# A two-pass graph attention layer with feed-forward: second-block transposes behind a third value chunk, value weights split ahead of centring, last group's transposes respread

### Which function is being tuned?

```python
n2e_mask = incidence_matrix.transpose(0, 2, 1)
edge_features = _attn(eq, nk, nv, n2e_mask)                      # eq, nk, nv: projections of x
edge_features = _ln(edge_features + pe, norm1_g, norm1_b)
node_updates = _attn(nq, ek, ev, incidence_matrix)               # nq from x; ek, ev from edge_features
node_features = _ln(pe + node_updates, norm2_g, norm2_b)
h = jax.nn.gelu(_lin(node_features, ffn_w1, ffn_b1), approximate=False)
out = _ln(node_features + _lin(h, ffn_w2, ffn_b2), norm3_g, norm3_b)
x = _layernorm(x + out)
```

### Which lines change?

TensorE's transposes of the second block of the previous group move from behind the second of the four value chunks to behind the third. VectorE's split of pass two's value weights (group 15) and of the first two feed-forward weight pieces (group 31) moves from behind the query split to ahead of the centring. In group 31 the transposes of block 1 move from the end of step 2 (ahead of the scores) to the start of step 3, those of block 2 from behind the weighing to ahead of it, and those of block 3 stay behind it.

```diff
@@ VectorE, body, step u
                     value_rest(g, parity, u + 1)
                 elif not at(g, last_group - 1):
                     value_rest(g + 1, 1 - parity, 0)
+                if u == 2 and own != after:
+                    if after == 1:
+                        weights_low(1, "v")
+                    else:
+                        feed_forward.low(dve, 0)
+                        feed_forward.low(dve, 1)
                 if u == 2 and not starts(g):
                     centre(dve, g - 1, 1 - parity)
                 if not first:
...
                 key_low(g, own, u)
                 query_low(g, own, u)
-                if u == 2 and own != after:
-                    if after == 1:
-                        weights_low(1, "v")
-                    else:
-                        feed_forward.low(dve, 0)
-                        feed_forward.low(dve, 1)
                 if u < 2:
@@ TensorE, values
-                if midway is not None and c == 1:
+                if midway is not None and c == 2:
                     turn(pe, *midway)
@@ TensorE, body
             for u in range(C):
+                if at(g, last_group - 1) and u == 3:
+                    turn(pe, g - 1, 1 - parity, 1)
                 keys(g, parity, own, u)
                 queries(g, parity, own, u)
+                if at(g, last_group - 1) and u == 3:
+                    turn(pe, g - 1, 1 - parity, 2)
                 if u >= 2:
                     weigh(pe, g, parity, u - 2)
...
-                if u == 3 and not starts(g):
+                if u == 3 and not starts(g) and not at(g, last_group - 1):
                     turn(pe, g - 1, 1 - parity, 2)
                 if u < 2:
                     values(g, parity, own, u + 2)
                 elif not at(g, last_group - 1):
                     values(g + 1, 1 - parity, after, u - 2, (g - 1, 1 - parity, 1) if u == 2 and not starts(g) else None)
-                if at(g, last_group - 1):
-                    if u == 2:
-                        turn(pe, g - 1, 1 - parity, 1)
-                    if u == 3:
-                        turn(pe, g - 1, 1 - parity, 3)
+                if at(g, last_group - 1) and u == 3:
+                    turn(pe, g - 1, 1 - parity, 3)
                 scores(g, u, 0)
                 scores(g, u, 1)
```

### What does the profiler show before the change?

The page is one execution under the profiler, slowest core; times in us unless marked ns, Lnnn a source line. Parts: engine busy times, 40 slices in busy tenths (PEclk is TensorE's granted clock), DMA queues, the critical chain, the costliest instruction groups (busy, mean ns, idle before and its releaser), DMA issues.

```text
span 2918.5 us, 50564 instructions
## 1 busy us (share of the span) xinstructions
PE 2862.3 (98%) x17920; PEld 2396.2 (82%) x17920; DVE 1744.8 (60%) x5684; ACT 1551.6 (53%) x4138; POOL 1094.2 (37%) x995
## 2 busy tenths in 40 slices
PE   9999999999999999999989999999999999999997
PEld 7888888888788888888868888888888888888886
DVE  7888888888888888888863233332233332233333
ACT  6777777777778787887854222222222222222221
POOL 3443434434355454654513322233321233321233
PEclk9999999999999999999999999999999999999998
DMA  7555555555567666766653110111110101110101
GB/s 200 121 123 124 123 121 120 115 132 119 139 164 173 161 167 161 180 172 162 163 146 122 58 53 34 43 43 57 57 57 29 52 34 57 57 57 29 67 6 58
DMA packets 488013, 296.08 MB, mean 101 GB/s; under 512 B 278912, under 2 KB 410112, under 8 KB 487808
## 3 DMA queue, kind: packets, MB, share of 16 engines
q1 hardware_dynamic: 487808, 293.49, 38.5%
HBM read 159.21 MB, written 67.11 MB: 78 GB/s over the span
## 4 chain that ended last, share of the span: by engine, by line
PE 94%; ACT 2%; DVE 2%; issue 1%; DMA 0%; SPq 0%; POOLq 0%; POOL 0%; DVEq 0%; ACTq 0%
PE proj L871 34%; PE proj L1320 24%; PE score L1334 12%; PE proj L1334 12%; PE score L922 6%; PE att_out L855 5%; PE att_turn L837 2%; ACT turned L477 1%; ACT att_probs L520 0%; DMA ffn_weight_raw<-in_w 0%; DVE normed L697 0%; DVE ffn_stats L1217 0%; DMA att_weight_v_raw<-in_n2e_v_w 0%; DVE att_p_lo L769 0%; DVE att_stats L702 0%
## 5 line engine op out<-in xcount | busy, mean ns | idle before, releaser
L1253 DVE TENSOR_TENSOR hidden_lo<-hidden,hidden_hi 128x512 fp32r<-128x512 f32 x256 | 186.9, 730 | 936.0 <-ACT hidden_hi L1105 936.0
L1112 ACT ACTIVATE hidden<-proj,ffn_bias 128x512 f32<-128x512 f32 x256 | 176.6, 690 | 996.7 <-PE proj L1320 996.6
L520 ACT ACTIVATE att_probs<-att_probs,att_minus_max 128x128 f32<-128x128 f32 x1024 | 397.3, 390 | 87.0 <-DVE att_minus_max L760 87.0
L769 DVE TENSOR_TENSOR att_p_lo<-att_probs,att_p_hi 128x512 f16<-128x512 f32 x256 | 212.3, 868 | 150.7 <-ACT att_p_hi L527 150.7
L1172 POOL TENSOR_TENSOR source_lo<-source_raw,source_hi 128x512 fp32r<-128x512 f32 x60 | 79.4, 1324 | 449.6 <-ACT source_hi L1123 449.6
L760 DVE CUSTOM_DVE_ANT_0 att_probs<-score,att_mask 128x128 f32<-128x128 f32 x1024 | 225.8, 285 | 34.7 <-PE score L922 34.2
L621 POOL CAST att_v<-att_v_rest 128x512 bf16<-128x512 f32 x128 | 95.6, 747 | 400.6 <-DVE att_v_rest L736 400.6
L477 ACT ACTIVATE turned<-att_turn,att_shift,att_gain 128x128 f32<-128x128 f32 x512 | 192.9, 458 | 69.9 <-PE att_turn L837 69.9
L871 PE MATMUL proj<-weight_v_hi,source_hi 128*128 128x512 f32 x512 | 216.4, 423 | 10.0 <-DVE weight_v_lo L718 7.2
L636 POOL TENSOR_TENSOR source_lo<-source_raw,source_hi 128x512 fp32r<-128x512 f32 x128 | 163.3, 1298 | 131.9 <-ACT source_hi L543 131.9
L871 PE MATMUL proj<-source_hi,weight_k_hi 128*128 128x512 f32 x512 | 201.6, 394 | 2.3 <-DVE weight_k_lo L718 2.3
(11 more groups left out here) (148 smaller groups left out, 8256.9 us busy)
## 6 DMA issues: line engine op xcount, KB each, us to landing
att_tokens<-in_x SPq DMA_DIRECT2D x128, 256.0 KB, 3.2
edges_t<-turned SPq DMA_DIRECT2D x64, 256.0 KB, 2.7
source_raw<-edges_t SPq DMA_DIRECT2D x16, 1024.0 KB, 6.0
att_query_raw<-in_x_t SPq DMA_DIRECT2D x16, 1024.0 KB, 7.5
nodes_t<-turned SPq DMA_DIRECT2D x64, 256.0 KB, 2.9
source_raw<-nodes_t SPq DMA_DIRECT2D x16, 1024.0 KB, 6.1
normed<-nodes SPq DMA_DIRECT2D x16, 1024.0 KB, 5.6
ffn_weight_raw<-in_x SPq DMA_DIRECT2D x16, 1024.0 KB, 8.1
```

Of the source, the lines that this page charges most:

```text
L520: nc.scalar.activation(probs[:, j, :], probs[:, j, :], ACT.Exp, bias=minus_max[:, j:j + 1], scale=-1.0, accum_out=row_sum[:, side, j:j + 1 ...
L769: nc.vector.tensor_tensor(p_lo[:, 4 * h:4 * h + 4, :], probs[:, 4 * h:4 * h + 4, :], p_hi[:, 4 * h:4 * h + 4, :], ALU.subtract).then_inc(p ...
L1112: nc.scalar.activation(hidden[:, c % 2, :], up_bank[c % 2][:], ACT.Gelu, bias=bias_1[:, c:c + 1]).then_inc(activated, 1)
L1253: nc.vector.tensor_tensor(hidden_lo[:, c % 2, :], hidden[:, c % 2, :], hidden_hi[:, c % 2, :].bitcast(F32), ALU.subtract).then_inc(hidden_ ...
```

### What were the times without the change?

| | |
|---|---|
| median of three runs | 2919.3 us (2918.19 to 2920.08) |
| profiled execution, its own time | 2920.29 us |
| its span | 2918.5 us |
| TensorE matmul busy | 2862.3 us (98% of the span) |
| VectorE busy | 1744.8 us (60%) |
| ScalarE busy | 1551.6 us (53%) |
| GpSimd busy | 1094.2 us (37%) |
| mean granted TensorE clock | 0.994 |

### What was expected?

The prediction took TensorE, busy 98% of the span, to bound both attention passes; 13.3 + 1.5 - 1.0 = 13.8 us saved from 2919.3 us gave 2905.5 us, 8 times in 10 between 2902 and 2911.

### Did it help?

The edit hardly moved the run time (-0.49%).

The changed kernel takes 2905.24 us (median of five runs, 2904.38 to 2907.91) against 2920.02 us of the kernel before beside it (five runs, 2918.19 to 2921.47). The ratio is 0.9951, with a 95% interval of 0.994 to 0.9963. The profiled executions have spans of 2918.5 us before and 2903.4 us after, 15.1 us apart.

A forecast was written before the change was run, and what follows sets the result against it.

The forecast's parts named there:

- a loss of 0.46 us: Ordinary groups: second block's transposes start 0.69 us after the last matmul instead of 0.23 us, so 0.46 us are lost.
- three more matmuls, 0.69 us, cover a gap of 0.46 us: Ordinary groups: transposes behind a third value chunk get 0.69 us more matmuls ahead, so the 0.46 us wait should vanish.
- the first copy would start almost when it did: Ordinary groups: with the transposes moved, ScalarE's copy out of the one bank starts almost when it did.
- The strongest rival named: Later copy delays ScalarE's copies, scores lose the saving, boundary and last group lose 2 us each: about 2923 us; slower 0.02.
- the idle of 2.76 us: Pass boundary: TensorE idles 2.76 us for the value weights' low part; split ahead of centring, it is ready long before.
- the queries' low part comes 2.49 us later: Pass boundary: queries' low part, ending at 729.86, moves 2.49 us later to about 732.4; the scores must wait.
- 1.5 us are saved: Pass boundary: with VectorE's work unchanged and VectorE the next limit, 1.5 us counted as saved.
- the second block's transposes to come behind the scores: Last group: transposes follow the scores and ScalarE's in-order queue copies them before its exponentials; nothing is won there.
- 1.0 us on that: Last group: loss counted for ScalarE copying the second block's transposes before its exponentials, 1 us.
- ordinary groups 13.3: The transposes' wait for ScalarE's copy vanishes in 29 groups: 29 x 0.46 = 13.3 us saved.
- The sum was 13.8 us: Whole kernel: 13.3 + 1.5 - 1.0 = 13.8 us saved, from 2919.3 to 2905.5 us.
- The main term: Wait for ScalarE's copy in the ordinary groups, 29 x 0.46 = 13.3 us saved.

### Why was the prediction right, and where its terms were off?

**The cause of the gain.** The changed kernel is 15.1 us shorter by the traces and 14.8 us by the medians (2905.24 us against 2920.02 us). The cause of 13.7 us of it is that in 29 of the 32 groups (all but group 0, group 15 at the pass boundary and the last, group 31) TensorE no longer waits for ScalarE's copy of the first block out of the single transpose bank: 0.47 us for each. Three runs show it. With this move alone the kernel took 2907.17 us beside 2919.11 us before. With the transposes left where they were and the copy cut from 1.51 us to 0.80 us it took 2906.78 us. With the transposes one chunk earlier instead of later it took 2940.51 us, 0.69 us more lost in each group. The rest of the change, 2.0 us won at the boundary and 1.2 us lost in group 31, is read from traces alone: the ratios of the whole change and of the move alone, 0.9951 and 0.9957, have overlapping intervals.

**Reading the loss by starts.** The prediction took the trace's 0.30 us idle for a loss of 0.46 us, and this step was right: the idle is counted from a matmul's modelled end, and matmuls overlap. Starts are 0.23 us apart in the steady stream, and 0.69 us where the wait was. The sum of idles alone (29 times 0.3 us) would have given 8.7 us of the 13.7 us.

**The slack of one more chunk.** The prediction had three more matmuls, 0.69 us, cover a gap of 0.46 us. They do: the second transposes start 2.54 us behind the first, where the copy had held them to 2.32 us, so 0.22 us are to spare. The prediction also said that the first copy would start almost when it did. It starts 0.67 us behind the first transposes in both kernels, and the second copy 3.18 us behind them where it was 2.99 us. In none of the 29 groups do the scores wait. The strongest rival named was that the saved time comes back as a wait of the scores for the low parts. Such a wait shows only at the boundary and in group 31, where VectorE now has a weight split ahead of that part.

**The pass boundary: the wait right, the clock left out.** Forecast was that the idle of 2.76 us before the value projection goes, that the queries' low part comes 2.49 us later and holds the scores, and that 1.5 us are saved. The 1.5 us were a judgement and not a sum. The idle is gone. (Its row in the trace names no cause; that it ended 0.78 us behind the start of the value weights' split, and went when this split moved, bears the reading out.) TensorE was held 0.55 us by the centring instead, which the forecast did not name, and 0.91 us by the queries' low part, which ended at 725.75 us: 2.75 us later than before, once the lead of 6.86 us is taken off. That is 1.30 us less waiting.

But up to the next wait that VectorE ends in both kernels (for the key weights' low part) the lead grows by 2.62 us, from 6.86 to 9.48 us. The other 1.3 us, by this difference an estimate, are the half clock behind the idle of the kernel before: 0.50 from 731.60 to 733.40 us, where the changed kernel has 1.00 from 721 to 725 us. The prediction left it out.

Behind this, the profiled execution lost 0.61 us again. The next two waits, first in the changed kernel, then in the one with the feed-forward split put back, whose code is the same up to group 31:

```profile
741.14 0.50 PE L871 MATMUL proj<-source_hi,weight_k_hi 128*128 128x512 f32 x1 [2.33 <-DVE weight_k_lo L718]
746.78 0.79 PE L871 MATMUL proj<-att_query_hi,weight_q_hi 128*128 128x512 f32 x1 [2.59 <-DVE att_query_lo L776]
```

```profile
740.54 0.58 PE L870 MATMUL proj<-source_hi,weight_k_hi 128*128 128x512 f32 x1 [2.33 <-DVE weight_k_lo L718]
746.18 0.50 PE L870 MATMUL proj<-att_query_hi,weight_q_hi 128*128 128x512 f32 x1 [1.04 <-DVE att_query_lo L776]
```

In both, and in the kernel before (750.62 and 756.26 us), the second wait ends 5.64 us behind the first: VectorE and ScalarE set both ends, and the changed kernel's lead stays at 9.48 us. So a longer second wait costs nothing by itself; its length only tells at which clock TensorE did the 12 matmuls ahead of it. What costs is the clock behind it. The windows of the changed kernel (us, then busy us of PE, PEld, DVE, ACT and POOL with their counts, granted clock, DMA share, GB/s):

```profile
741.14:744.19 3.05, 3.05 (x12) 2.17 (x12) 2.35 (x4) 1.63 (x4) 0.00 (x0) 1.00 0.00 0
743.50:746.70 3.20, 0.69 (x4) 0.22 (x2) 2.47 (x5) 2.18 (x4) 0.00 (x0) 1.00 0.01 3
746.70:747.50 0.80, 0.72 (x2) 0.62 (x3) 0.80 (x10) 0.53 (x3) 0.00 (x0) 0.53 0.00 0
747.50:751.00 3.50, 3.50 (x12) 2.72 (x10) 2.17 (x13) 3.50 (x16) 1.31 (x2) 0.62 0.24 77
```

And the first of these stretches with the split put back, where the half clock came ahead of the second wait and was hidden in it:

```profile
740.91:744.20 3.29, 3.29 (x9) 2.61 (x8) 2.55 (x5) 1.87 (x5) 0.00 (x0) 0.50 0.01 2
```

In the changed kernel matmuls started 0.43 us apart behind the second wait in place of 0.23 us, and from the first of these query matmuls to the next transposes it took 5.59 us where it had been 4.03 us. Of these 1.56 us 0.95 us came back, as a later wait of 0.69 us for the queries' low part also went. So the boundary gave 2.0 us in this execution and 2.6 us in the other. That the forecast of 1.5 us lies so near is partly luck: it left out a gain of about 1.3 us and a loss of 0.6 us, both of the clock.

**Group 31: right sign, and the forecast's reason.** The prediction expected the second block's transposes to come behind the scores, and ScalarE, which works in order, to copy them ahead of its exponentials; it put 1.0 us on that, again as a judgement. From the last transposes ahead of group 31 to the first feed-forward matmul 1.18 us were lost. The chain ran as said: the scores waited for the queries' low part (4.21 us), the second block's transposes came behind the scores, and ScalarE copied them first:

```profile
1462.49 1.51 ACT L477 ACTIVATE turned<-att_turn,att_shift,att_gain 128x128 f32<-128x128 f32 x4 [5.85 <-PE att_turn L837]
1463.88 0.41 ACT L520 ACTIVATE att_probs<-att_probs,att_minus_max 128x128 f32<-128x128 f32 x1
```

The exponentials begin 9.42 us behind group 31's first transposes, where it had been 7.87 us. With the feed-forward split put back behind the query split and all else as in the changed kernel, the scores waited 2.11 us and the exponentials began at 7.86 us again. From the last transposes ahead of group 31 to the first feed-forward matmul it took 42.59 us, where the changed kernel had 43.68 us and the kernel before 42.50 us. So this split's place costs 1.09 us of the 1.18 us.

**What the prediction left out: the feed-forward's start.** The sum stopped at group 31, as if all behind it moved along unchanged. It doesn't. The six traces:

| kernel | clock at the stage's start | last wait at the stage's start ends, us behind the first matmul | clock behind this wait | stage, us |
|---|---|---|---|---|
| before | 1.00 | 21.87 | 0.50 | 1428.07 |
| copy halved | 1.00 | 21.75 | 0.52 | 1428.04 |
| move behind the third chunk alone | 0.50 | 23.62 | 0.50 | 1430.17 |
| move behind the first chunk | 0.50 | 23.60 | 0.50 | 1430.61 |
| changed, feed-forward split put back | 0.50 | 23.54 | 0.50 | 1430.75 |
| changed | 1.00 | 23.42 | 1.00 | 1427.76 |

The first four have the same code from group 31 on, and still two of them start the stage at the half clock and take over 2 us more. So the code of this stage alone does not set its clock. The runs of one kernel spread as far: the kernel before took from 2917.6 us, at a mean granted clock of 0.994, to 2921.94 us, at 0.992, in seven. One trace doesn't give the stage's time to better than 2 to 3 us; what decides between the two levels stays open. Whether the changed kernel's full clock behind the last wait belongs to the change, its single trace does not show. The omission was worth 0.31 us in this trace.

The terms and what they measured: ordinary groups 13.3 against 13.7 us, boundary 1.5 against 2.0 us, group 31 -1.0 against -1.2 us, the kernel's start 0 against 0.2 us, the feed-forward 0 against 0.3 us. The sum was 13.8 us, and 15.1 us came out by the traces. The main term was worked out from rows and came out; that the small ones add up so closely is luck. So is the last digit of the time: 2905.5 us was forecast from 2919.3 us before, and beside the changed kernel's 2905.24 us the kernel before took 2920.02 us, so the time is 0.3 us off and the gain 1.0 us.

### What carries over to other kernels?

Where one engine's stream is nearly solid, read a wait's cost from the starts of its neighbours and not from the idle that the profile prints, and multiply it by the number of groups: 0.47 us, 29 times, was 13.7 of the 15.1 us here. To hide a copy out of a single buffer, count the work that lies over it, and move the next use just far enough; a shorter copy does the same. At a stage boundary or in a last group the next limit stands close behind the one that is removed, so follow the second and third engine's queues there, and look at the clock behind each new idle, in more than one trace, before crediting a gain: here a half-clock stretch ahead of a wait that another engine ends was hidden in that wait, and one behind it was paid for in part.

### What did the runs show of the hardware?

TensorE's granted clock was 0.50 to 0.53 behind several idles, and not behind all: it was 0.53 at the end of a 2.59 us wait at the boundary, and stayed at 1.00 behind a 2.34 us wait in the feed-forward's start. Nor did the same code and the same wait always give the same level: behind the 2.33 us wait for the key weights' low part it stayed at 1.00 in the changed kernel, and fell to 0.50 within 0.4 us in the one with the feed-forward split put back. At the lower level (0.50, 1.2 GHz) 512-column matmuls started 0.43 us apart, at the upper (1.00, 2.4 GHz) 0.23 us. The Trainium skill, "TensorE: Matmul & The Clock Gate", section "Wait — 56ns, not 53.3ns?", gives 426.7 ns cold and 215.7 ns warm from start to start for 512 columns. At the lower level the trace agrees; at the upper the fp32r matmuls here stand 0.23 us apart, a little slower, and that decides here.

VectorE's instructions stretched while GpSimd was busy, and by about the same sum whichever came first. VectorE in the stretch of the boundary, before and then after (busy us and mean ns of one):

```profile
L678 DVE TENSOR_SCALAR att_even_sum<-att_even_sum,att_moments,att_rstd 128x512 f32<-128x512 f32 x4 | 4.0, 1069 | 0.0
L718 DVE TENSOR_TENSOR weight_v_lo<-att_weight_v_raw,weight_v_hi 128x512 fp32r<-128x512 f32 x4 | 2.5, 685 | 0.0
```

```profile
L718 DVE TENSOR_TENSOR weight_v_lo<-att_weight_v_raw,weight_v_hi 128x512 fp32r<-128x512 f32 x4 | 5.0, 1300 | 0.0
L678 DVE TENSOR_SCALAR att_even_sum<-att_even_sum,att_moments,att_rstd 128x512 f32<-128x512 f32 x4 | 1.9, 534 | 0.0
```

GpSimd splits values and adds the bias in just the time behind the value split. Before the change the centring fell into it, after the change the weights' split: the one that fell into it took about twice as long, and the sum was 6.5 us and 6.9 us. ScalarE was busy throughout both stretched parts, but also for 1.4 of the 1.9 us of the quick centring, so its work alone does not stretch it. The Trainium skill, "GPSIMD Engine Reference", section "1. Specifications", says that GpSimd's SBUF interfaces are shared with VectorE and contend with VectorE instructions in a two-port mode or with two SBUF inputs. By that rule the trace agrees for the weights' split, which has two SBUF inputs; that the centring runs in a two-port mode no row here shows. No run took GpSimd's work away, so this cause is argued from the overlap alone.
